# The most frequent expert of a mixture-of-experts layer moves from the slots of the loop to a stage behind it

**Profiler page.** The page is one execution under the profiler, slowest core; times in us unless marked ns, Lnnn a source line. Parts: engine busy times, 40 slices in busy tenths (PEclk is TensorE's granted clock), DMA queues, the critical chain, the costliest instruction groups (busy, mean ns, idle before and its releaser), DMA issues.

```text
span 353.3 us, 8247 instructions
## 1 busy us (share of the span) xinstructions
PE 279.2 (79%) x1487; PEld 222.1 (63%) x1488; DVE 261.8 (74%) x712; ACT 175.9 (50%) x421; POOL 173.8 (49%) x186
## 2 busy tenths in 40 slices
PE   0113499869649999999999998986799699959794
PEld 0002264436539888878788886865698588849541
DVE  4999949984427888887798886675588488855666
ACT  1473555311126666656676765454376467735400
POOL 6002502327677777775477776776643234431300
PEclk9999999999958999999999999899899999997999
DMA  6999999706975777899688888888676445799733
GB/s 246 378 423 422 422 421 420 299 20 186 305 230 163 250 219 233 231 268 281 216 254 274 245 284 246 258 240 264 209 237 187 137 115 179 218 391 422 270 130 119
DMA packets 38759, 91.08 MB, mean 258 GB/s; under 512 B 6173, under 2 KB 25417, under 8 KB 35660
## 3 DMA queue, kind: packets, MB, share of 16 engines
q1 hardware_dynamic: 18812, 56.01, 46.2%
q10 hardware_dynamic: 12816, 15.36, 15.5%
q0 software_dynamic: 7104, 19.45, 14.6%
HBM read 46.85 MB, written 46.57 MB: 264 GB/s over the span
## 4 chain that ended last, share of the span: by engine, by line
PE 39%; DMA 21%; DVE 19%; issue 9%; SPq 5%; ACT 3%; DVEq 1%; POOL 1%; ACTq 1%; POOLq 0%
PE bank L1149 16%; PE bank L1188 13%; DMA rows<-xs 9%; DMA d_ring<-w_down 8%; PE bank L1174 4%; PE bank L1143 4%; DVE x L985 3%; DMA xc<-ctx_kn 2%; SPq L392 2%; DMA xs<-xw,sidx 2%; SPq L395 2%; DVE gtop L822 1%; POOL xs L525 1%; DVE x L793 1%; SPq L295 1%
## 5 line engine op out<-in xcount | busy, mean ns | idle before, releaser
L543 POOL DMA_INDIRECT ys<-early,home x84 | 88.2, 1050 | 82.1 <-DVE early L976 64.6
L1188 PE MATMUL bank<-d_ring,early_c 88*128 x336 | 90.5, 393 | 0.8 <-issue 0.5
L525 POOL DMA_INDIRECT xs<-xw,sidx x64 | 67.7, 1058 | 28.9 <-issue 25.8
L342 DVE TENSOR_TENSOR gu_lo<-early_c,gu_hi 128x704 fp32r<-128x704 f32 x87 | 77.0, 885 | 0.9 <-ACT gu_hi L338 0.6
L338 ACT ACTIVATE gu_hi<-early_c 128x704 fp32r x87 | 67.9, 782 | 4.1 <-SPq L399 4.1
L1188 PEld LDWEIGHTS bank<-d_ring,early_c 88*128 88x128 f32 x336 | 59.4, 195 | 10.8 <-issue 4.2
L1149 PE MATMUL bank<-gu_hi,r_hi 128*128 128x352 f32 x170 | 64.0, 377 | 0.5 <-DVE r_lo L348 0.5
L1149 PE MATMUL bank<-gu_hi,r_lo 128*128 128x352 f32 x170 | 56.7, 334 | 0.0
L1149 PE MATMUL bank<-gu_lo,r_hi 128*128 128x352 f32 x170 | 56.5, 332 | 0.0
L651 ACT ACTIVATE early_c<-bank 88x256 f32<-88x256 f32 x84 | 32.0, 381 | 45.9 <-PE bank L1174 45.9
L661 ACT ACTIVATE early_t<-bank 128x176 f32<-128x176 f32 x84 | 26.7, 318 | 46.8 <-PE bank L1149 29.8
(11 more groups left out here) (215 smaller groups left out, 272.7 us busy)
## 6 DMA issues: line engine op xcount, KB each, us to landing
xs<-rows SPq DMA_DIRECT2D x17, 1348.0 KB, 31.2
rows<-xs ACTq DMA_DIRECT2D x89, 168.5 KB
early_c<-w_gu SPq DMA_DIRECT2D x37, 352.0 KB, 4.2
d_ring<-w_down SPq DMA_DIRECT2D x36, 176.0 KB
late<-ys SPq DMA_DIRECT2D x2, 1024.0 KB, 6.7
xc<-ys SPq DMA_DIRECT2D x2, 1024.0 KB, 11.4
ys<-early,home POOLq DMA_INDIRECT x84
xc<-x SPq DMA_DIRECT2D x2, 512.0 KB, 4.6
```

What stands on the lines that cost most here:

```text
L342: v.tensor_tensor(gu_lo[:, b:b + 1, :], gu_ring[:, bass.ds(nth % R, 1), :], gu_hi[:, b:b + 1, :].bitcast(fp32), ALU.subtract).then_inc(glo ...
L525: pool.indirect_dma_start(out=xs, out_offset=bass.IndirectOffsetOnAxis(ap=sidx[:, c, at:at + 1], axis=0), in_=xw[:, c, :], in_offset=None, ...
L543: pool.indirect_dma_start(out=ys, out_offset=bass.IndirectOffsetOnAxis(ap=home[:, place:place + 1], axis=0), in_=y[:, place, :], in_offset ...
L1188: ins = pe.matmul(OB[b][:, 0:H], iT[:, b, s, :], d_ring[:, place, s, :], start=(s == 0), stop=(s == 1))
```

**Timings so far.**

| what | value |
|---|---|
| time, median of 3 | 356.15 us (356.07 to 359.79) |
| profiled execution | 355.06 us, its span 353.3 us |
| slots run (stores, L543) | 84 |
| PE / DVE / ACT / POOL busy | 279.2 / 261.8 / 175.9 / 173.8 us |
| product of the gate (L355, 128x176), mean | 335 ns |
| one slot on PE, undisturbed: turns L1143, L1174, then L1149, L1188 | 0.22 + 0.22 + 0.97 + 0.87 us |
| scatter of all pairs begins (L525) | 76.39 us |
| first seven planes issued (L448) | 306.95 to 315.50 us |
| eighth plane issued (L453), output issued (L457) | from 338.34, from 348.64 us |

**Task.**

```python
# T = 1024 tokens, H = 256, E = 64 experts, 8 per token, I = 176
x = x + attention_like(_layernorm(x), ctx)        # two fp8-quantised operands, one product per batch
xf = _layernorm(x)
scores = sigmoid(xf @ gate_w.T)
choice = scores + e_bias                          # best 4 of 8 groups, then the best 8 experts
cw[token, expert] = 2.5 * score / sum of the 8 chosen scores, and 0 for the others
for e in range(64):
    y += (silu(xf @ Wg[e].T) * (xf @ Wu[e].T)) @ Wd[e].T * cw[:, e:e+1]
x = x + y + shared_expert(xf)
```

**Change tried.** The expert with the most tokens gets no slots: its offset is put far beyond the list (`FAR`), so that the scatter drops its rows, and its slots are left out of the count. Its weights still go through the rings. Behind the loop, eight chunks of 128 tokens each run through this expert straight from `xfT`, the normalised tokens in SBUF, all 1,024 of them; the result is weighted with `dense_w` (zero for tokens that did not choose the expert) and added to `fin`, and in each chunk three planes are added on VectorE. Two more planes are added on TensorE behind that, two whole ones and then the eighth, in four pieces, on VectorE. All planes are now loaded without waiting for the sum, the last two when the loop is over. The eighth plane in `ys` is filled with zeros at the start. `all_*` are the new semaphores.

```diff
@@ -60,8 +60,9 @@
     YRING = Y_QUADS * R
     QROWS = R * P
     FILLS = QUADS * R // RING + 1
-    PLANES_ON_PE = 3
-    assert Y_QUADS * QROWS <= T * TOPK
+    PLANES_BESIDE, PLANES_ON_PE = 3, 2
+    assert Y_QUADS * QROWS <= T * (TOPK - 1)
+    FAR = 2.0 * MAX_SLOTS
     UNCHOSEN = 1.0 * TOPK
     PAD_TAIL = 3.0 + 64.25 * 2.0 ** -14
     HALF = 127.0 / 256.0
@@ -213,7 +220,7 @@
         late = sb("late", [P, 2 * PLANE])
         homes = [(late, 2), (xc, 2), (s_int_f, 1)]
         back = [place[:, n * PLANE:(n + 1) * PLANE].rearrange("p (c h) -> p c h", c=C) for place, count in homes for n in range(count)]
-        back += [xfT[:, :, :].rearrange("p k t -> p (k t)").rearrange("p (c h) -> p c h", c=C), xf, back[0]]
+        back += [xf, y[:, 0:C, :], y[:, C:2 * C, :]]
 
         bank = [ctx.enter_context(nc.psum_tensor(f"bank{b}", [P, 512], fp32)) for b in range(8)]
         XT, GB, IT, OB = bank[0:2], bank[2:4], bank[4:6], bank[6:8]
@@ -353,6 +362,35 @@
             v.wait_ge(silu_ok, count)
             b = r % 2
             v.tensor_tensor(inter[:, b, :], silu[:, b, :], GB[b][:, I:GU], ALU.mult).then_inc(inter_ok, 1)
+
+        def tokens(c):
+            return xfT[:, :, c * P:(c + 1) * P]
+
+        def all_high(act, c):
+
+            if c >= 2:
+                act.wait_ge(all_gu, c - 1)
+            act.activation(r_hi[:, c % 2, :, :], tokens(c), ACT.Copy).then_inc(all_hi, 1)
+
+        def all_low(v, c):
+            v.wait_ge(all_hi, c + 1)
+            if c >= 2:
+                v.wait_ge(all_gu, c - 1)
+            v.tensor_tensor(r_lo[:, c % 2, :, :], tokens(c), r_hi[:, c % 2, :, :].bitcast(fp32), ALU.subtract).then_inc(all_lo, 1)
+
+        def all_gated(act, c):
+
+            act.wait_ge(all_gu, c + 1)
+            if c >= 2:
+                act.wait_ge(all_inter, c - 1)
+            act.activation(silu[:, c % 2, :], GB[c % 2][:, 0:I], ACT.Silu).then_inc(all_silu, 1)
+
+        def all_combined(v, c):
+
+            v.wait_ge(all_silu, c + 1)
+            if c >= 2:
+                v.wait_ge(all_turned, c - 1)
+            v.tensor_tensor(inter[:, c % 2, :], silu[:, c % 2, :], GB[c % 2][:, I:GU], ALU.mult).then_inc(all_inter, 1)
 
         def shared_gate(act, u):
 
@@ -386,6 +424,7 @@
             pads = xs[:, :].rearrange("(a p r) n -> a p r n", p=P, r=RING)
             for a in range(FILLS):
                 sp.dma_start(pads[a, :, :, :], rows[:, :, :]).then_inc(filled, 16)
+            sp.dma_start(ys[(TOPK - 1) * T:TOPK * T, :].rearrange("(p c) h -> p c h", c=C), back[0]).then_inc(filled, 16)
             sp.wait_ge(regs_ok, 1)
 
             def used_expert(n):
@@ -440,17 +479,13 @@
             sp.wait_ge(ranks_ok, 1)
             for k in range(TOPK):
                 at = TOPK - 1 - k
-                complete = sp.value_load(rank_tab[0:1, at:at + 1], min_val=16, max_val=16 * QUADS)
+                if k < TOPK - 2:
+                    complete = sp.value_load(rank_tab[0:1, at:at + 1], min_val=16, max_val=16 * QUADS)
+                else:
+                    complete = quads * 16
                 for r in range(R):
                     sp.wait_ge(y_back[r], complete)
-                plane = ys[k * T:(k + 1) * T, :].rearrange("(p c) h -> p c h", c=C)
-                if k < TOPK - 1:
-                    sp.dma_start(back[k], plane).then_inc(back_in[k], 16)
-                else:
-                    sp.wait_ge(pe_sum, 1)
-                    for a in range(LAST):
-                        cs = slice(a * CL, (a + 1) * CL)
-                        sp.dma_start(back[k][:, cs, :], plane[:, cs, :]).then_inc(final_in[a], 16)
+                sp.dma_start(back[k], ys[k * T:(k + 1) * T, :].rearrange("(p c) h -> p c h", c=C)).then_inc(back_in[k], 16)
 
             for a in range(LAST):
                 sp.wait_ge(y_sum, a + 1)
@@ -518,13 +554,13 @@
             pool.wait_ge(cw_ok, 1)
             pool.wait_ge(place_ok, 1)
             pool.wait_ge(rank_ok, 1)
-            pool.wait_ge(filled, FILLS * 16)
+            pool.wait_ge(filled, FILLS * 16 + 16)
             for k in range(TOPK):
                 at = TOPK - 1 - k
                 for c in range(C):
                     pool.indirect_dma_start(
                         out=xs, out_offset=bass.IndirectOffsetOnAxis(ap=sidx[:, c, at:at + 1], axis=0),
-                        in_=xw[:, c, :], in_offset=None, bounds_check=MAX_SLOTS * P - 1, oob_is_err=True).then_inc(rank_st[k % 2], 16)
+                        in_=xw[:, c, :], in_offset=None, bounds_check=MAX_SLOTS * P - 1, oob_is_err=False).then_inc(rank_st[k % 2], 16)
                     if k > 0 and c == HC - 1:
                         rank_stored(k - 1)
             rank_stored(TOPK - 1)
@@ -663,6 +699,20 @@
                     load_rows(bass.ds(i * QROWS + (r + AHEAD) * P, P), waiteds[odd][r], (odd * R + r + AHEAD) % RING)
 
             loop_over_quads(act, quads, quad)
+            act.wait_ge(rT_ok, quads * R + 2)
+            act.wait_ge(inter_ok, quads * R + 1)
+            for c in range(2):
+                all_high(act, c)
+            all_gated(act, 0)
+            for c in range(C):
+                act.wait_ge(all_turned, c + 1)
+                act.activation(iT[:, c % 2, :, :], IT[c % 2][0:I0, 0:2 * P].rearrange("p (s t) -> p s t", s=2),
+                               ACT.Copy).then_inc(all_iT, 1)
+                if c + 2 < C:
+                    all_high(act, c + 2)
+                if c + 1 < C:
+                    all_gated(act, c + 1)
+
             for place in range(RING):
                 act.wait_ge(row_in[place], ((quads * R + (RING + R - place)) // RING) * 16)
                 act.sem_inc(act_go, 1)
@@ -870,13 +920,18 @@
             step(v.scalar_tensor_tensor(order_key[:, :], early_key[:, :], 2.0 * T, base_key[:, :], ALU.mult, ALU.add))
             step(v.tensor_scalar(winv[:, :], winv[:, :], SCALE, None, ALU.mult))
             settle()
+            step(v.max(most[:, :], order_key[:, 0:E]))
             step(v.tensor_scalar(ntl[:, :], ntl[:, :], ROUND, ROUND, ALU.add, ALU.subtract))
             v.tensor_scalar(before_f[:, :], order_key[:, 0:E], order_key[:, E:E + 1], None, ALU.is_gt).then_inc(before_ok, 1)
             settle()
+            step(v.tensor_tensor(dense_col[:, :], order_key[:, E:E + 1], most[:, 0:1], ALU.is_ge))
+            settle()
+            v.tensor_scalar(dense_far[:, :], ident[0:E, 0:E], dense_col[:, 0:1], FAR, ALU.mult, ALU.mult).then_inc(far_ok, 1)
             v.wait_ge(before_ok, 1)
             v.tensor_tensor(rank_by[:, :], before_f[:, :], own_apart[:, :], ALU.add).then_inc(rank_by_ok, 1)
             v.tensor_tensor(cw, cw, winv[:, :].unsqueeze(2).to_broadcast([P, C, E]), ALU.mult).then_inc(cw_ok, 1)
             step(v.tensor_scalar(has[:, :], ntl[:, 0:1], 1.0, None, ALU.min))
+            step(v.tensor_scalar(routed_col[:, :], dense_col[:, :], -1.0, 1.0, ALU.mult, ALU.add))
             v.tensor_tensor(trie_bf[:, :], before_f[:, :], ident[0:E, 0:E], ALU.add).then_inc(ntl_ok, 1)
 
             v.wait_ge(pre_ps, 1)
@@ -894,7 +949,8 @@
             v.tensor_scalar(sidx[:, :, :], pos8[:, :, :], -1.0, None, ALU.add).then_inc(place_ok, 1)
 
             v.tensor_reduce(rank_low[:, :], pos8[:, :, :].rearrange("p c k -> p k c"), X, ALU.min).then_inc(low_ok, 1)
-            v.tensor_copy(nh_bf[:, 0:1], ntl[:, 0:1]).then_inc(ntl_ok, 1)
+            v.tensor_tensor(nh_bf[:, 0:1], ntl[:, 0:1], routed_col[:, :], ALU.mult).then_inc(ntl_ok, 1)
+            step(v.tensor_tensor(routed_ntl[:, :], ntl[:, 0:1], routed_col[:, :], ALU.mult))
             v.tensor_copy(nh_bf[:, 1:2], has[:, :]).then_inc(ntl_ok, 1)
             v.tensor_reduce(rank_top[:, :], pos8[:, :, :].rearrange("p c k -> p k c"), X, ALU.max).then_inc(top_ok, 1)
 
@@ -929,9 +985,14 @@
             step(v.tensor_scalar(start_tab[:, :], bank[0][0:1, NEED:NEED + AHEAD], -1.0, None, ALU.add))
             settle()
             v.sem_inc(regs_ok, 1)
+            step(v.tensor_scalar(dense_row[:, :], offset[:, :], float(MAX_SLOTS * P), None, ALU.is_ge))
             shared_mult(v, UNITS - 1)
+            settle()
+            step(v.tensor_tensor(key[:, :, :], cw, dense_row[:, :].unsqueeze(1).to_broadcast([P, C, E]), ALU.mult))
             for c in range(2):
                 vector_out(v, c)
+            settle()
+            step(v.tensor_reduce(dense_w[:, :], key[:, :, :], X, ALU.add))
             v.wait_ge(top_ps, 1)
             v.tensor_reduce(top_col[:, :], bank[0][0:TOPK, TURN:TURN + P], X, ALU.max).then_inc(max_ok, 1)
             vector_out(v, 2)
@@ -979,14 +1040,36 @@
 
             loop_over_y(v, quads, quad)
 
+            v.wait_ge(rT_ok, quads * R + 2)
+            for c in range(2):
+                all_low(v, c)
+            v.wait_ge(iT_ps, quads * R)
+            all_combined(v, 0)
             v.wait_ge(sh_fin, C)
-            for k in range(PLANES_ON_PE, TOPK - 1):
+            for c in range(C):
+                if c + 2 < C:
```

(92 more changed lines are left out.)

**Predicted.** It took the last slots, then VectorE's work behind the loop, as the path: 26.7 us removed, 21.7 and 0.8 added, about 4 gained, 1.5 taken back. It predicted 353.5 us, 8 times in 10 between 347.5 and 359.5.

**Outcome.** Slower: a run takes 1.2% more time than it did.

The kernel with the change took 362.91 us (median of 10 runs), beside 358.13 us for the kernel before in the same runs: a ratio of 1.0117, 95% interval 1.0064 to 1.0171. It is slower by about 1.2%; 353.5 us were predicted.

The account below looks back on a forecast made before the run.

Parts of the forecast that it names:

- The step that failed: VectorE leaving the loop: 1.5 us of the gain taken back, since the 3.34 us in "issue" may grow.
- strongest way to the other side: Behind the loop: a 7 us gap plus chunks of 3.5 instead of 2.6 us, giving about 363 us; no separate chance.
- Filling the stage: Start of the new stage behind the loop: some 4 us to fill the pipeline, beside about 20 us of chunks.
- The slower clock: TensorE at the lower clock in the new stage: chunks of 3.5 us instead of 2.6; no separate chance.
- 8 slots and 2 quads gone: End of the slot loop: the most frequent expert fills eight slots, so 84 slots become 76 and 21 quads 19.
- 26.7 less 0.8 predicted: Up to the loop's end: about 26.7 us of slots leave the path; choosing the expert adds perhaps 0.8 us on VectorE.
- 2.6 predicted: Each chunk behind the loop: 2.6 us on VectorE with handovers, more than TensorE's 2.1 us.
- remaining planes and pieces: Behind the chunks: two whole planes 4.6 us, against four (9.3 us) before; four pieces 0.6 us more each, 2.4 in all.
- the 8.70 us: Last eight slots of the loop before: plane loads delay the rows, by 8.70 us at one place.
- +7.0 us instead of -2.7: Whole kernel: 26.7 - 21.7 - 0.8, about 4 us gained, with 1.5 us taken back.
- the chunks (18.6 instead of 20): New stage behind the loop: eight chunks take about 20 us, at 2.6 us each.

Follow-up runs that it names:

- late planes: The kernel with the change, with SyncE issuing the first plane load only after VectorE's first operation behind the loop: 359.29 us, 1.0071 of the kernel before.

**Why the prediction was wrong.**

- **Main cause.** The change is slower, 362.91 us against 358.13, because VectorE needs 12.18 us to get from the loop to the new stage, where it needed 3.68 before to get to the sums. By the trace it waits for instructions twice: 5.18 us on the jump over the unrolled quads that are not run, and 6.16 us on the jump back to the head of a loop in which nothing is left. With the loop's upper bound lowered so that VectorE doesn't go back to its head, the gap was 5.05 us and the kernel took 353.88 us, 0.9886 of the kernel before (0.9803 to 0.9970).
- **The step that failed** is the one that took back 1.5 us of the gain for the gap on leaving the loop: it took the 3.34 us of before as the size and allowed a little growth. That was too small by 7 us, as one wait had become two and each had grown. With the planes loaded only after the gap the two waits were 2.27 and 3.30 us; under the loads, at 403 GB/s, 5.18 and 6.16. The prediction had named the gap as the strongest way to the other side, at 7 us together with chunks of 3.5 us at the lower clock, which would give about 363 us. That 362.91 us were measured is luck: the gap was 12 us and the chunks took 2.3.
- Why the first wait is new: the loop's body is unrolled over eight quads. In the kernel before 21 quads ended at the sixth of an eight, and VectorE reached the end of the body 0.6 us after the failed test; 19 quads end at the fourth, and five unrolled quads lie in between instead of three. That the distance decides is read from these two traces; it was not tried by itself. The Trainium skill, "Runtime: NRT & Kernel Launch", section "Instruction fetch mechanics", says that prefetch is sequential and that a taken branch to a target outside the two pages held forces a fetch of the page by DMA. The trace agrees as far as it goes, with packets of the instruction queue in each wait (one in the 5.18 us, three in the 6.16) and none in the 7 us ahead of them; which pages were held it doesn't show.
- **The gap was taken over from a place where it was mostly hidden.** The prediction's start was the end of the kernel before, in which VectorE's 3.34 us seemed to lie on the path. With the jump back taken out of the kernel before, its gap was gone and the time unchanged within the interval (1.0023, 0.9970 to 1.0076), since TensorE's sums of 14 us ran beside it; about 1.1 of the 3.68 us were gained by the traces. In the new stage TensorE's first product needs VectorE's first subtraction, and nothing runs beside the gap.
- **Filling the stage** was put at 4 us and took 7.7. About 2.6 us of it are TensorE's clock: after 14.6 us without work it was granted half (1.2 GHz), and with matmuls that nobody needs in the gap, at full clock, the way from the first product to the first weighted sum fell from 7.17 to 4.59 us (the time, 1.0101 against 1.0117, isn't set apart). The slower clock had been named as a rival for the whole stage; it held only for the filling (0.50), and the eight chunks had 0.96. The other 1.1 us was estimated too low; what it consists of wasn't tried.
- **What was right:** 8 slots and 2 quads gone, -25.8 us to the end of VectorE's loop (26.7 less 0.8 predicted); 2.3 us for a chunk (2.6 predicted, with VectorE as the limit; TensorE was as busy, 17.33 against 17.10 of 18.6 us, and the chain of waits ran over VectorE from 331.9 to 341.5 us and over TensorE at either end); 10.0 us for the remaining planes and pieces (9.6 by the prediction's prices: 4.6 for two planes, 2.4 and 2.6 for the two additions of each piece). One reading was off without harm: the 8.70 us put down as the delay of the rows by the plane loads are the whole time of that load in the chain, not the delay alone.
- The sum: +7.0 us instead of -2.7, so 9.7 us apart in the spans. 7.3 us are the gap (12.18 less the 3.34 and 1.5 allowed), 3.7 the filling, -1.4 the chunks (18.6 instead of 20), and the small rest is how the parts join.

**What to carry to other kernels.**

Code that is moved behind a loop with run-time bounds starts with that loop's exit: look in the chain of waits for "issue" between the last operation inside and the first one outside, count the jumps, and ask what ran beside them before. Here the two jumps cost 2.3 and 3.3 us with the plane loads held back and 5.2 and 6.2 us while they were on their way, so loads that a loop used to run beside can hold up the very instructions that follow once the loop ends among them. A bound that fits the count saves the last jump: here it made the difference between 1.2% slower and 1.1% faster. It has to hold for every count that can come, though; the bound of 24 quads was set for the 19 of this input, where up to 32 are foreseen.

**What the runs showed of the hardware.**

- The price of a wait for instructions depended on the DMA traffic: 2.27 and 3.30 us at 24 GB/s, 5.18 and 6.16 us at about 400 GB/s. Under the loads the first packet of the instruction queue began 3.4 and 2.5 us after the start of the wait, without them 0.5 us after it.
- ScalarE left its loop in 2.31 us with the change and in the same 2.31 us with late planes. With the change that was from 307.46 to 309.77 us, and the first plane began to move at 309.26 us, so most of its exit lay ahead of the loads; how it would fare among them isn't shown.
- Moving the planes behind the gap shortened it by 5.8 us and the time by little: the same loads then held up the first chunk by 3.23 us, and with it TensorE and its clock (0.82 over the eight chunks, 0.96 with the loads inside the gap).
